# Attention in a fused transformer layer: later reciprocals, single small transfers, a third bias buffer, and weighted sums in 12 pieces

**Profiler page.** How to read it: one execution, slowest core, us unless ns; L and a number is a source line. 1 busy time by engine, 2 the same in 40 slices (tenths; PEclk the granted TensorE clock), 3 DMA queues, 4 the chain that set the end, 5 groups by cost and what they waited for, 6 DMA issues and landing times. The chain is left out here.

```text
span 4032.0 us, 65012 instructions
## 1 busy us (share of the span) xinstructions
PE 3423.1 (85%) x22516; PEld 2196.5 (54%) x22516; DVE 2159.1 (54%) x5133; ACT 2146.7 (53%) x4135; POOL 1321.0 (33%) x1787
## 2 busy tenths in 40 slices
PE   7994989898988989898989898665289999999993
PEld 4552444444444444443444444555278888888882
DVE  5676777677777777776767777344311111111115
ACT  4554777777777777776777777111032222222221
POOL 2333333333333333333333333033522222222221
PEclk9997999999999999998999999877599999999996
DMA  6665343434243433333343423643256665665656
GB/s 201 210 219 96 60 79 60 63 70 80 60 61 62 76 76 54 70 68 66 59 79 62 61 60 62 167 158 117 77 198 197 195 193 193 193 193 193 193 192 209
DMA packets 288057, 481.93 MB, mean 120 GB/s; under 512 B 66050, under 2 KB 172164, under 8 KB 269314
## 3 DMA queue, kind: packets, MB, share of 16 engines
q1 hardware_dynamic: 250114, 425.30, 41.0%
q0 software_dynamic: 26880, 35.87, 4.2%
q10 hardware_dynamic: 10752, 16.78, 1.1%
HBM read 323.47 MB, written 153.89 MB: 118 GB/s over the span
## 5 line engine op out<-in xcount | busy, mean ns | idle before, releaser
L744 DVE CUSTOM_DVE_ANT_0 tot<-sc,gbias 128x1024 f32<-128x1024 f32 x1024 | 1240.3, 1211 | 80.9 <-POOL gbias L612 52.3
L612 POOL TENSOR_SCALAR gbias<-slab_a,gs 128x484 f32<-128x484 f32 x1024 | 697.6, 682 | 1215.2 <-DVE negm L744 1160.2
L798 ACT ACTIVATE probs<-tot,negm 128x640 f32<-128x640 f32 (+2 forms) x1024 | 766.1, 748 | 369.1 <-DVE negm L744 368.3
L645 PE MATMUL sc<-ks,qs 120*128 120x512 bf16 x2048 | 633.6, 391 | 311.8 <-DVE negm L744 268.4
L1306 ACT ACTIVATE f_hid<-f_ph,f_w_up 128x256 f32<-128x256 f32 x576 | 272.7, 473 | 721.2 <-PE f_ph L1267 721.2
L807 ACT ACTIVATE far_t<-fb 128x512 f32<-128x512 f32 (+1 forms) x1024 | 579.1, 566 | 99.5 <-PE fb L682 87.6
L756 DVE COPY near_t<-pb 128x256 f32<-128x256 f32 (+1 forms) x1024 | 397.3, 388 | 235.1 <-PE pb L666 223.5
L1267 PE MATMUL f_ph<-f_xt,f_w_up 128*128 128x256 f32 x2304 | 511.1, 380 | 5.3 <-DMA f_w_up<-in_w_up 4.6
L1279 PE MATMUL f_py<-f_w_down,f_hid 128*128 128x256 f32 x2304 | 509.0, 379 | 0.0
L817 ACT ACTIVATE near_t<-pa 128x256 f32<-128x256 f32 (+1 forms) x1024 | 447.9, 437 | 95.4 <-PE pa L657 69.6
L1267 PEld LDWEIGHTS f_ph<-f_xt,f_w_up 128*128 128x128 f32 x2304 | 439.0, 191 | 65.9 <-DMA f_w_up<-in_w_up 5.0
(11 more groups left out here) (164 smaller groups left out, 2912.4 us busy)
## 6 DMA issues: line engine op xcount, KB each, us to landing
f_w_down<-in_w_down SPq DMA_DIRECT2D x72, 1152.0 KB, 5.3
f_w_up<-in_w_up SPq DMA_DIRECT2D x72, 1028.0 KB, 7.9
xg_d<-fill SPq DMA_DIRECT2D x16, 1820.0 KB, 7.2
ks<-k_d SPq DMA_DIRECT2D x192, 128.0 KB
qs<-q_d SPq DMA_DIRECT2D x192, 128.0 KB
f_xin<-xg_d SPq DMA_DIRECT2D x72, 260.0 KB, 5.2
v_d<-vt SPq DMA_DIRECT2D x16, 1024.0 KB, 6.2
vs<-v_d SPq DMA_DIRECT2D x32, 512.0 KB, 12.4
```

What stands on the lines that cost most here:

```text
L612: pool.tensor_scalar(gbias[x % NG][:, SIDE:SIDE + BAND], slab[:, hh, :], gs[u % 2][:, i, hh:hh + 1], 1.0, ALU.mult, ALU.mult).then_inc(gbi ...
L645: mm = pe.matmul(sc[:, x % 2, c * 512:(c + 1) * 512], qs[u % 2][0:120, hh, i * P:(i + 1) * P], ks[u % 2][0:120, hh, c * 512:(c + 1) * 512] ...
L744: dve.tensor_tensor_reduce(tot[x % 2][:], sc[:, x % 2, :], gbias[x % NG][:, w:w + N], -1.0, 3.0e38, ALU.add, ALU.min, negm[h % 2][:, c:c + ...
L798: act.activation(probs[x % 2][:, 0:hi - lo], tot[x % 2][:, lo:hi], ACT.Exp, bias=negm[h % 2][:, c:c + 1], scale=-1.0).then_inc(near_done, 1)
```

**Starting point.**

| what | value |
|---|---|
| time, median of 3 runs | 4038.39 us (4027.9 to 4046.78) |
| profiled execution | 4033.75 us, span 4032.0 us |
| PE, DVE, ACT, POOL busy | 85%, 54%, 53%, 33% of the span |
| the bias add and maximum (L744, DVE) | x1024, mean 1211 ns |
| the copy of turned blocks (L756, DVE) | x1024, mean 388 ns |
| the near exponential (L798, ACT) | x1024, mean 748 ns |
| the far exponential (L807, ACT) | x1024, mean 566 ns |
| granted TensorE clock, 900 to 1200 us | 0.95 |

**Computes.**

```python
gate_out = gate_a * (gate_b * gru_const - 1.0) + 2.0
gated_bias = gate_out * pos_bias[None]          # pos_bias depends on j - i only
scores = jnp.einsum('bhid,bhjd->bhij', q, k) * scale + gated_bias
attn = jax.nn.softmax(scores, axis=-1)
out = jnp.einsum('bhij,bhjd->bhid', attn, v)
out = out.transpose(0, 2, 1, 3).reshape(B, N, E)
return out @ Wo.T + bo
# then x = _layernorm(x + attn), expert feed-forward, x = _layernorm(x + ffn)
```

**Modification.** The sums leave in one transfer and the reciprocals come back in one, where each took four. The reciprocal is issued 33 steps after the start of a half (before 29), the multiplication 40 (before 35). The product is written over the spread reciprocals, and the two result tiles go. The gated bias has three buffers for two. Pairs of 256-column pieces of the weighted sums become pieces of 512 columns, 12 in place of 15, set on steps by a table. The fill of the expert rows goes in 112 transfers of 260 KB, one each nine steps and each behind the scores of its step, where it went in 16 of 1820 KB.

```diff
@@ -47,7 +47,7 @@
 XW = E + 4
 NETS = NE + 1
 NTILE = (T * TOPK + NETS * (RT - 1)) // RT
-FILL = 7
+FILL = 1
 PIECES_Q = (0, 0, 1, 0, 2, 1)
 PIECES_K = (0, 1, 0, 2, 0, 1)
 
@@ -419,17 +419,19 @@
 NX = NH * NR
 NEAR_A = (((0, 1), (0, 1), (0, 1, 2), (1, 2, 3)), ((4, 5, 6), (4, 5, 6), (4, 5), (5, 6)))
 NEAR_B = (((2,), (2, 3), (3, 4), (5, 4)), ((2, 3), (7, 3), (6, 7), (7,)))
-NEAR_AV = (((1, 0, 4), (2, 0, 2), (2, 2, 2), (0, 0, 3), (3, 1, 3), (4, 2, 2), (5, 3, 1)),
-           ((6, 0, 4), (5, 0, 2), (5, 2, 2), (7, 1, 3), (4, 0, 3), (3, 0, 2), (2, 0, 1)))
+NEAR_AV = (((1, 0, 4), (2, 0, 4), (0, 0, 3), (3, 1, 3), (4, 2, 2), (5, 3, 1)),
+           ((6, 0, 4), (5, 0, 4), (7, 1, 3), (4, 0, 3), (3, 0, 2), (2, 0, 1)))
 FAR = ((((6, 0, 4),), ((7, 0, 4),), ((5, 0, 3), (3, 0, 1)), ((4, 0, 2), (0, 3, 1))),
        (((1, 0, 4),), ((0, 0, 4),), ((2, 1, 3), (4, 3, 1)), ((3, 2, 2), (7, 0, 1))))
 NF = 4 * len(FAR[0])
-FAR_AV = (((0, 6, 0, 2, 0), (0, 6, 2, 2, 2), (1, 7, 0, 2, 0), (1, 7, 2, 2, 2), (2, 5, 0, 3, 0), (2, 3, 0, 1, 3), (3, 4, 0, 2, 0), (3, 0, 3, 1, 2)),
-          ((0, 1, 0, 2, 0), (0, 1, 2, 2, 2), (1, 0, 0, 2, 0), (1, 0, 2, 2, 2), (2, 2, 1, 3, 0), (2, 4, 3, 1, 3), (3, 3, 2, 2, 0), (3, 7, 0, 1, 2)))
+FAR_AV = (((0, 6, 0, 4, 0), (1, 7, 0, 4, 0), (2, 5, 0, 3, 0), (2, 3, 0, 1, 3), (3, 4, 0, 2, 0), (3, 0, 3, 1, 2)),
+          ((0, 1, 0, 4, 0), (1, 0, 0, 4, 0), (2, 2, 1, 3, 0), (2, 4, 3, 1, 3), (3, 3, 2, 2, 0), (3, 7, 0, 1, 2)))
+FAR_READ = (1, 2, 4, 6)
+AV_STEP = (0, 2, 3, 5, 6, 6, 7, 9, 11, 12, 13, 14)
 NEAR_N = len(NEAR_AV[0])
 AV_N = NEAR_N + len(FAR_AV[0])
-FAR_AT, AV_AT, RAW_AT, INV_AT, END_AT = 6, 10, 25, 29, 35
-assert REACH <= 2 * P and NF == NR and AV_N < NR
+FAR_AT, AV_AT, RAW_AT, INV_AT, END_AT = 6, 10, 25, 33, 40
+assert REACH <= 2 * P and NF == NR and AV_N == len(AV_STEP) and AV_STEP[-1] < NR
 
 
 def window(i):
@@ -447,7 +449,7 @@
 def attend(nc, a, q_d, k_d, far_d, v_d, gate_d, slab_d, neg_d, rc_d, ot_d, ident, xg_d, acc_d, fill, filled):
 
 
-    NG, NFB = 2, 3
+    NG, NFB = 3, 3
     with ExitStack() as es:
         def sb(name, shape, dt=F32):
             return es.enter_context(nc.sbuf_tensor(name, shape, dt))
@@ -473,7 +475,6 @@
         sums = sb("sums", [P, NR])
         rsum = sb("rsum", [P, NR])
         rcb = sb("rcb", [P, 512])
-        ot = [sb(f"ot{k}", [P, 512]) for k in range(2)]
         sc = es.enter_context(nc.psum_tensor("sc", [P, 2, N], F32))
         pa = es.enter_context(nc.psum_tensor("pa", [P, 4, P], F32))
         pb = es.enter_context(nc.psum_tensor("pb", [P, 4, P], F32))
@@ -488,10 +489,10 @@
         neg_turned, neg_read, neg_step, neg_split, neg_out, neg_in = (sem(n) for n in ("neg_turned", "neg_read", "neg_step", "neg_split", "neg_out", "neg_in"))
         far_done, far_exp, weighed, raw_done = (sem(n) for n in ("far_done", "far_exp", "weighed", "raw_done"))
         sums_in, recip_done, rc_out, rcb_in, ot_done = (sem(n) for n in ("sums_in", "recip_done", "rc_out", "rcb_in", "ot_done"))
-        ot_stored = [sem("ot_stored0"), sem("ot_stored1")]
+        ot_stored = sem("ot_stored")
         block = es.enter_context(nc.Block())
         QK = 16 * 16
-        assert SPARE // RT // FILL == 16
+        assert SPARE // RT // FILL * 9 <= NX
 
         def where(x):
 
@@ -540,8 +541,7 @@
 
             def sums_out(h):
                 sp.wait_ge(raw_done, h + 1)
-                for hh in range(4):
-                    sp.dma_start(sums[32 * hh:32 * hh + 32, :], raw[32 * hh + D:32 * hh + D + 1, :].rearrange("p (q r) -> p q r", r=NR)).then_inc(sums_in, 16)
+                sp.dma_start(sums[:], raw[D:P:32, :].rearrange("p (q r) -> p q r", r=NR)).then_inc(sums_in, 16)
 
             def recips_out(h):
                 sp.wait_ge(recip_done, h + 1)
@@ -550,14 +550,14 @@
             def recips_in(h):
                 sp.wait_ge(rc_out, (h + 1) * 16)
                 if h >= 1:
-                    sp.wait_ge(ot_done, h)
-                for hh in range(4):
-                    sp.dma_start(rcb[32 * hh:32 * hh + 32, :], rc_d[h % 2, hh:hh + 1, :].to_broadcast([32, 512])).then_inc(rcb_in, 16)
+                    sp.wait_ge(ot_stored, h * 16)
+                spread = bass.AP(rc_d.tensor, h % 2 * 2048, [[512, 4], [0, 32], [1, 512]])
+                sp.dma_start(rcb[:], spread).then_inc(rcb_in, 16)
 
             def store(h):
                 g, b, s = h // 2 // B, h // 2 % B, h % 2
                 sp.wait_ge(ot_done, h + 1)
-                sp.dma_start(ot_d[g, b, :, s * 512:(s + 1) * 512], ot[h % 2][:]).then_inc(ot_stored[h % 2], 16)
+                sp.dma_start(ot_d[g, b, :, s * 512:(s + 1) * 512], rcb[:]).then_inc(ot_stored, 16)
 
             sp.dma_start(tot[0][96:128, :], a["c_ind"]).then_inc(ind_in, 16)
             load_slab(0)
@@ -587,12 +587,12 @@
                     recips_out(due(x, INV_AT + 1))
                 if due(x, INV_AT + 3) is not None:
                     recips_in(due(x, INV_AT + 3))
-                if x % 64 == 40 and x < NX:
-                    row = x // 64 * (FILL * RT)
+                if x % 9 == 4 and x // 9 < SPARE // RT // FILL:
+                    sp.wait_ge(scores_done, x)
+                    row = x // 9 * (FILL * RT)
                     sp.dma_start(xg_d[row:row + FILL * RT, :].rearrange("(n p k) e -> p n (k e)", p=P, k=2),
                                  fill[:].rearrange("p (o e) -> p o e", o=1).to_broadcast([P, FILL, 2 * XW])).then_inc(filled, 16)
-            for k in range(2):
-                sp.wait_ge(ot_stored[k], 16 * NH // 2)
+            sp.wait_ge(ot_stored, 16 * NH)
 
         @block.gpsimd
         def _(pool):
@@ -715,8 +715,9 @@
                 if 1 <= x <= NX:
                     turn(x - 1)
                 h, m = (x - NR - AV_AT) // NR, (x - NR - AV_AT) % NR
-                if 0 <= h < NH and m < AV_N:
-                    weigh(h, m)
+                for n in range(AV_N):
+                    if 0 <= h < NH and AV_STEP[n] == m:
+                        weigh(h, n)
                 h, t = (x - NR - FAR_AT) // NR, (x - NR - FAR_AT) % NR
                 if 0 <= h < NH:
                     far(h, t)
@@ -762,16 +763,14 @@
                 dve.tensor_copy(nfull[:], pb[0:NR, 2, :]).then_inc(neg_read, 1)
 
             def invert(h):
-                dve.wait_ge(sums_in, (h + 1) * 64)
+                dve.wait_ge(sums_in, (h + 1) * 16)
                 if h >= 1:
                     dve.wait_ge(rc_out, h * 16)
                 dve.reciprocal(rsum[:], sums[:]).then_inc(recip_done, 1)
 
             def finish(h):
-                dve.wait_ge(rcb_in, (h + 1) * 64)
-                if h >= 2:
-                    dve.wait_ge(ot_stored[h % 2], h // 2 * 16)
-                dve.tensor_tensor(ot[h % 2][:], raw[:], rcb[:], ALU.mult).then_inc(ot_done, 1)
+                dve.wait_ge(rcb_in, (h + 1) * 16)
+                dve.tensor_tensor(rcb[:], raw[:], rcb[:], ALU.mult).then_inc(ot_done, 1)
 
             for x in range(NX + NR + END_AT + 1):
                 if x < NX:
@@ -802,7 +801,7 @@
                 g = 4 * h + f - NFB
                 w = sum(n for _, _, n in FAR[s][f]) * P
                 if hh == 0 and g >= 0:
-                    act.wait_ge(weighed, g // 4 * AV_N + NEAR_N + 2 * (g % 4 + 1))
+                    act.wait_ge(weighed, g // 4 * AV_N + NEAR_N + FAR_READ[g % 4])
                 act.wait_ge(far_done, h * NF + t + 1)
                 act.activation(far_t[(4 * h + f) % NFB][:, hh, 0:w], fb[:, 0:w], ACT.Exp).then_inc(far_exp, 1)
 
```

**Outcome.** Faster: a run takes 4.2% less time than it did.

The changed kernel takes 3869.91 us (median of 8 runs, 3868.43 to 3881.68) where the kernel before took 4038.85 us in the same comparison: ratio 0.9584, 95% interval 0.9566 to 0.9603. That is 169 us less, about half of the 323 us of the forecast, and outside its range.

The account below looks back on a forecast made before the run. Attention was taken as one chain of 1,024 steps shared by VectorE, ScalarE and TensorE, where a VectorE wait stalls all. Gains 243 + 45 + 25 + 10 = 323 us take 4038 to 3715 us, range 3650 to 3800 us.

Parts of the forecast that it names:

- Seeing that the loads delay the sums: Attention: the reciprocal waits 278.1 us in 32 waits because the sums' transfers are issued behind the next heads' load.
- Asking for the sums 6.7 us later leaves 35 us of the wait: Reciprocal's wait for the row sums: asked for four steps later, 35 us of the 278 us were taken to remain.
- The 1.9 us that one transfer in place of four was to bring: Row sums in attention: issuing one transfer for four was to save about 1.9 us of a typical wait.
- So 243 us go: Reciprocal's wait in attention: of 278 us, 35 stay and 243 us come off the kernel's time.
- 45 us for TensorE's slow clock behind each stall: Score matmuls after each reciprocal wait: an estimated 1.5 us lost to slow running, 32 times, 45 us gained.
- 25 us for the third bias buffer: VectorE's 52.3 us of waits for the gated bias should mostly vanish; half counted, 25 us.
- 10 us for the three mergers: Weighted sums: a quarter of 40 us counted, 10 us, as VectorE and ScalarE are about as full.
- 40 us of TensorE's time: Weighted sums: each merger saves 0.21 us, three per half-unit, 64 half-units, 40 us.
- The finer fills at nothing: Fill of the expert rows in smaller transfers: priced at no gain or loss.
- The single result buffer, also priced at nothing: One result buffer in attention: priced at nothing, since store and next load stand eleven steps apart.
- The feared other side: Late lone sums transfer moves the wait to step 33, 512-column steps stall VectorE: 4060 us; chance of slower 0.02.

**Why the prediction was half right.**

**The main cause.** The reciprocals' wait for the row sums, 278.1 us in 32 stalls, was removed by asking for them four steps later, and that is most of the gain: with the reciprocal and the multiplication issued later, and nothing else changed, the kernel went from 4036 to 3903 us. But the transfers that delayed the sums were the loads of the next unit's queries and keys, and the first scores of that unit need those loads one or two steps further on. With the sums out of the way TensorE stops there, 30 times for 3.6 us (107 us). With the loads left out, the changed kernel falls from 3870 to 3686 us and the kernel before from 4036 to 3744 us. Two waits on the same traffic lay on top of each other, and the profile named only the one that ended last.

**Seeing that the loads delay the sums: right.** Left without loads, the kernel before lost nearly all of that wait, 21.5 us staying of 278.1, with its short lag. The small transfer of the sums takes 2.2 us to land in the median (the last figure of the row), but 11 us when issued behind the loads (issue over at 1202.2 us, reciprocal released at 1213.4 us):

```profile
sums<-raw SPq DMA_DIRECT2D x256, 2.0 KB, 2.2
```

The Trainium skill, page "DMA: Bandwidth & Descriptors", section "Queues, rings and completion order", says that each DMA engine consumes the descriptors of a ring in their order, all transfers issued by SyncE sharing one row of rings. The trace agrees: those 11 us for 2.2, and last landings in the order of issue, loads at 1210.48 us, values at 1212.69, sums at 1213.40.

**Asking for the sums 6.7 us later leaves 35 us of the wait: right for the wait itself,** which fell to 13.6 us. **The 1.9 us that one transfer in place of four was to bring: too much, and not needed.** Behind the loads its issue took 1.27 us in the median (0.56 to 2.94) against 2.35 us for the four. With the four kept and only the steps moved, 13.9 us of the wait were left.

**"So 243 us go": the step that failed.** It took the end of this wait for the end of the stall. The later steps alone measured 133 us. What was missing was a second question, which other consumer waits for the same loads and when. It could be answered from the trace of the kernel before. The loads start at step 22, because their buffers come free only with the last far scores of the unit before (SyncE waited for those at 30 loads, 146.1 us), and are wanted by the scores at step 30. In one stall of that kernel TensorE was idle from 1206.36 us, the loads were in at 1210.48 us, and the scores went at 1214.95 us. Over its 30 such stalls TensorE was idle for 234 us, and 118 of them had passed before the loads were in; only the other 115 hung on the sums. The pace says the same: eight steps at the 1.77 us that the changed kernel without loads needs (1,024 steps in 1808 us) are 14.2 us, and the loads took 18.4 us, so by estimate 4.2 us are short. In a stall of the changed kernel TensorE was idle for 4.15 us.

**45 us for TensorE's slow clock behind each stall: failed with it.** The stalls became shorter and not fewer, and 28 of the 30 are still followed by the lower of the two clocks, 1.2 GHz instead of 2.4. After 4.15 us of idleness two pairs of score matmuls take 1.04 and 1.06 us, against 0.60 before and behind, until 1212.55 us, with a granted clock of 0.52:

```profile
1207.50:1212.30 4.80, 4.79 (x20) 2.23 (x20) 2.61 (x5) 2.26 (x5) 2.63 (x4) 0.52 0.16 47
```

From 400 us to the last scores, added up over the traces' records of the clock and the matmuls, TensorE was busy at the lower clock for 119 us before and for 130 us now. The granted clock of the scores' stretch was 0.95 before and is 0.96 now; without the loads it is 1.00 from 900 to 1800 us. As the price of the whole stalls, 243 and 45 us, together 288, were close to the 292 us by which the kernel before gained without loads; the later steps could reach only a part of it. The Trainium skill, page "TensorE: Matmul & The Clock Gate", section "What's actually happening", says that the throttled state is the default and that activity releases it. The trace agrees in the order of events: idle, slow, then fast.

**25 us for the third bias buffer: failed.** Two buffers again cost 5 us, within the uncertainty. VectorE's waits for GpSimd grew by 35.0 us and its waits for TensorE's turned blocks shrank by 30.7 us. VectorE is not the engine that sets the step.

**10 us for the three mergers** (pairs of pieces of the weighted sums made one), **because the other engines are about as full: too little.** Back in 15 pieces the kernel was 26 us slower, of the 40 us of TensorE's time that the forecast counted. TensorE sets the pace between the stalls: without loads it is busy for 296.63 of 300 us, VectorE for 264.85. That 25 and 10 us together come near the 33 us between the later steps alone (3903 us) and the whole change (3870 us) is luck: one was too much and the other too little.

**The finer fills at nothing: right.** With the 16 large fills the changed kernel took 3875.8 us. The single result buffer, also priced at nothing, was not tried alone.

**The feared other side,** the lone transfer of the sums landing so late that the wait only moves to step 33, did not come: 2 waits, 13.6 us. A wait did move, but from the sums to the loads.

**What to carry to other kernels.**

Before the removal of a wait is priced at its length, ask what the late transfer was queued behind, who else needs that traffic and how soon after: the gain ends at the next consumer's wait, here 133 us of 278. To see it ahead, set a load's time from issue to landing against the steps between its issue and its use, at the pace the kernel would have without the stall. A wait of an engine that does not set the pace can be worth about nothing, here 5 us of the 35 that came back, and the engine that sets it is best read in a stretch, or a run, without the stalls.

**What the runs showed of the hardware that was not expected.**

TensorE's slow time behind a stall does not follow the idle time alone. In the kernel before, 30 stalls of 7.8 us were followed by 119 us of work at the lower clock; in the changed kernel, with stalls of half that length, 3.6 us, it was 130 us, some 15 of them behind other waits; with the later steps alone 30 stalls of 3.5 us left 86 us, and 8 of them none at all. In that last kernel, one with a long slow stretch, from 1159.03 to about 1164 us (timeline of TensorE):

```profile
1159.03 1.04 PE L645 MATMUL sc<-ks,qs 120*128 120x512 bf16 x2 [3.73 <-DMA gs<-gate_d]
...
1162.48 1.06 PE L645 MATMUL sc<-ks,qs 120*128 120x512 bf16 x2
...
1164.92 0.60 PE L645 MATMUL sc<-ks,qs 120*128 120x512 bf16 x2
```

The five runs of that kernel differ the same way: 3884.03 us at a mean granted clock of 0.938, 3912.61 us at 0.930. So most stalls cost more than their idle time. The changed kernel loses 107 us in TensorE's waits on the loads, and 184 us go when the loads do. If half of the 130 us at the lower clock is lost, an estimated 65 us, that makes 172 with the 107.

The issue of a transfer is not of fixed length either. SyncE took 6.28 us for one 260 KB fill behind the loads (1199.23 us, shown above) and 0.48 us for the same fill in a quiet place (timeline of SyncE, kernel after):

```profile
1167.06 0.48 SPq L593 DMA_DIRECT2D xg_d<-fill  x1
```
